# A GNN kernel: four selection matrices moved within VectorE's turn, and 208 scatters moved one stage later

### What does this kernel compute?

```python
# per edge: a hidden row of 256 from the source's row and the edge's 32 features,
# a layer norm with gain and bias, a GELU, and a sum at the destination
h_agg = beta * msg_sum          # third layer
def mp(h):                      # fourth layer: sums by source
    agg = jax.ops.segment_sum(h[col], row, num_segments=n)
    return jax.nn.relu(agg / deg[:, None])
```

### What was edited?

The four selection matrices of a group are no longer all built in the last loop of VectorE's turn. Two are built right after the scaling, the other two behind the first two sums; in the places that come free the inverse square root takes a second step. The signal that the four matrices are ready is given behind the second sum instead of behind the fourth. BESIDE falls from 416 to 208, so that a scatter follows every second group of gathers, and the 208 others go ahead of pass 2's gathers (448 instead of 240).

```diff
-LATER_PARTS = {2: 240, 3: 100, 4: 140}
+LATER_PARTS = {2: 448, 3: 100, 4: 140}
 NOW = 6 * CHUNK
-BESIDE = 1 * T // 4
+BESIDE = T // 8
...
                     last.then_inc(z_free, 1)
+                    def choice(c):
+                        return v.tensor_scalar(cols(sel[b], c), iota, loc[:, bass.ds(q * 4 + c, 1)], None, ALU.is_equal)
+
+                    choice(0)
+                    choice(1)
                     chain = iter(())
                     if inside(q + 1):
                         dve.wait_ge(squares, q + 2)
...
                         if inside(q - 1):
                             add_sum(1 - b, c, pair[0][:, :], 2).then_inc(sum_stored, 1)
                         take(chain)
-                        one = v.tensor_scalar(cols(sel[b], c), iota, loc[:, bass.ds(q * 4 + c, 1)], None, ALU.is_equal)
+                        if c == 0:
+                            choice(2)
+                        elif c == 1:
+                            choice(3).then_inc(sel_ready, 1)
+                        else:
+                            take(chain)
                         if inside(q - 1):
                             dve.wait_ge(sum_stored, 4 * (q - 1) + c + 1)
-                    one.then_inc(sel_ready, 1)
```

### What does the profiler show before the change?

How to read it: one execution, slowest core, us unless ns; L and a number is a source line. 1 busy time by engine, 2 the same in 40 slices (tenths; PEclk the granted TensorE clock), 3 DMA queues, 4 the chain that set the end, 5 groups by cost and what they waited for, 6 DMA issues and landing times. The chain is left out here.

```text
span 17988.1 us, 257664 instructions
## 1 busy us (share of the span) xinstructions
PE 10876.0 (60%) x55629; PEld 8569.4 (48%) x55629; DVE 10827.8 (60%) x39352; ACT 2575.9 (14%) x6436; POOL 12619.2 (70%) x13124
## 2 busy tenths in 40 slices
PE   3444454888888438888777775344446777644444
PEld 1111110777777325555566665333335666633333
DVE  7767796888888777777544445444445444344444
ACT  0000000444444214444300000000000000000000
POOL 4777677677777727777777777677755777767775
PEclk7555555999999769999855555555555555555555
DMA  3111110233333211222322224222232222322224
GB/s 118 37 40 37 38 43 25 85 89 88 89 88 89 46 40 50 50 50 50 60 52 52 52 52 74 60 52 52 52 56 63 52 52 52 50 59 52 52 52 70
DMA packets 912575, 1045.38 MB, mean 58 GB/s; under 512 B 451104, under 2 KB 720296, under 8 KB 909602
## 3 DMA queue, kind: packets, MB, share of 16 engines
q0 software_dynamic: 446464, 793.91, 19.6%
q1 hardware_dynamic: 463586, 242.56, 4.8%
q10 hardware_dynamic: 2240, 6.40, 0.1%
HBM read 909.11 MB, written 132.86 MB: 58 GB/s over the span
## 5 line engine op out<-in xcount | busy, mean ns | idle before, releaser
L1525 DVE TENSOR_TENSOR acc<-acc,pair 128x128 f32 (+1 forms) x9984 | 3304.0, 331 | 4822.7 <-PE pair L973 3558.6
L973 PE MATMUL pair<-work 128*128 128x128 f32 x16640 | 3891.3, 408 | 3814.0 <-DMA work<-h_rows,idx 1673.0
L670 POOL DMA_INDIRECT work<-h_rows,idx x4992 | 4750.0, 952 | 1998.4 <-issue 1254.7
L973 PEld LDWEIGHTS pair<-work 128*128 128x128 f32 x16640 | 3368.1, 300 | 4102.1 <-issue 3476.5
L1514 DVE TENSOR_SCALAR work<-consts,loc 128x128 f32<-128x128 f32 x8320 | 1867.2, 299 | 865.1 <-DVE acc L1525 851.4
L670 POOL DMA_INDIRECT work<-l3a_rows,idx x1664 | 1576.5, 947 | 753.9 <-issue 389.8
L656 POOL DMA_INDIRECT work<-tab_p,idx x1664 | 1624.2, 976 | 676.0 <-issue 562.1
L636 POOL DMA_INDIRECT rec_d<-work,small x1568 | 1523.3, 971 | 682.5 <-issue 660.9
L670 POOL DMA_INDIRECT work<-l3b_rows,idx x1664 | 1578.2, 948 | 595.1 <-issue 389.8
L1009 PE MATMUL pair<-work,rel 128*128 128x512 bf16 x4992 | 1150.2, 380 | 0.0
L1111 PE MATMUL pair<-w1b,work 128*128 128x256 f32 x3328 | 1022.5, 389 | 164.0 <-ACT work L749 96.5
(11 more groups left out here) (257 smaller groups left out, 14043.0 us busy)
## 6 DMA issues: line engine op xcount, KB each, us to landing
work<-h_rows,idx POOLq DMA_INDIRECT x4992, 2.5
rec_d<-acc SPq DMA_DIRECT2D x8, 3762.0 KB, 44.8
acc<-rec_d SPq DMA_DIRECT2D x13, 2304.0 KB
work<-rec_d SPq DMA_DIRECT2D x208, 144.0 KB, 2.4
work<-tab_p,idx POOLq DMA_INDIRECT x1664
work<-l3a_rows,idx POOLq DMA_INDIRECT x1664, 2.6
work<-l3b_rows,idx POOLq DMA_INDIRECT x1664, 2.5
rec_d<-work,small POOLq DMA_INDIRECT x1568
```

Of the source, the lines that this page charges most:

```text
L670: pool.indirect_dma_start(out=ring_128[:, slot, :], out_offset=None, in_=TABLES[n][:, :], in_offset=bass.IndirectOffsetOnAxis(ap=idx[:, t: ...
L973: last = mm(pair[h][:, at + c * P:at + (c + 1) * P], ring_128[:, slot + c, :], cols(sel_p[s], c), start=True, stop=True)
L1525: return v.tensor_tensor(dst, dst, srcv, ALU.add)
```

### How fast was the old version?

| what | value |
|---|---|
| median of 3 runs | 17990.65 us (17979.29 to 17991.45) |
| the profiled execution's own time | 17989.88 us |
| its span | 17988.1 us |
| busy share of the span: PE, DVE, ACT, POOL | 60%, 60%, 14%, 70% |
| L645 scatters within the message pass | x416, mean 998 ns |
| L645 scatters after it | x480, mean 1055 ns |
| first of the 240 scatters in front of pass 2 starts | 5980.60 us |

### What was expected?

VectorE was taken to bound the message pass: 17990 us, less 35 us from its turn, plus 10 us for scatters overrunning stage 1, gave 17965 us. The range was 17920 to 18005 us, 8 times in 10.

### Did it help?

Change in run time: +0.25%.

The kernel became slower: 18036.76 us (median of 13 runs, 18031.86 to 18042.63) against 17992.44 us for the kernel before in the same comparison (13 runs), a ratio of 1.0025 with a 95% interval of 1.0018 to 1.0033. The profiled execution took 18033.66 us with a span of 18031.9 us, 43.8 us longer than before.

What follows compares the result with a forecast made beforehand.

Steps and rivals of the forecast that it cites:

- What sets the pace: Message pass: VectorE paces a group's 6.78 us; GpSimd needs 6.4 us, and TensorE's wait for the matrices is off the path.
- The earlier signal for the matrices: Message pass, TensorE: signalling the selection matrices earlier gains little by itself, since its hidden product then waits for VectorE's scaling.
- The overrun of the scatters: Stage 1: 448 scatters end near 6599 us, pass 2's gathers now start near 6588 us; gives back about 10 us.
- the sum over VectorE's turn: Message pass: 0.30 us less, 0.21 us more, net 0.09 us saved for each of 416 groups, 35 us.
- Its two terms: VectorE's turn: about 0.30 us less at its end; about 0.21 us more after the scaling, 0.40 us less 0.19 us hidden.
- the strongest way to the other side: Early matrices cost VectorE what they save while scatters overrun stage 1 by 15 to 25 us: 18010 us.

### Why was the prediction wrong?

The forecast was 17965 us, 25 us faster, and the kernel took 18036.8 us, 44 us slower than the one before.

**What sets the pace was right.** VectorE paces the message pass, and neither GpSimd nor TensorE does. With 208 scatters moved behind the pass and nothing else changed, a group of tiles took 6.77 us as before, and GpSimd's wait for the hidden product rose from 36.9 to 194.4 us in 1200 us. With the signal that starts TensorE's sums given later and nothing else changed, TensorE idled 0.61 instead of 0.47 us per group, and the time stayed (ratio 1.0001). The earlier signal for the matrices brought nothing that shows either: in the kernel after, TensorE's sums then waited for the other signal of the same turn, that the sums before are added, 0.66 us per group.

**The overrun of the scatters was about right and did not matter.** Forecast were scatters ending some 10 us behind stage 1, the dense stage between the message pass and pass 2, and 10 us lost. Moved alone, they overran it by 12.4 us, but 8.4 us of that came out of a wait that GpSimd has after its first 16 gathers of pass 2 (18.9 us before, 10.5 us then). The ratio was 1.0 (0.9991 to 1.0009).

**The step that failed is the sum over VectorE's turn, its work for one group of four tiles: 0.30 us less at its end, 0.21 us more after the scaling, net 0.09 us less.** It counted the data operations and took the gap of 0.54 us behind the last root step (the last of the ten small operations of an inverse square root) as unchanged, so that it left out what VectorE's instruction queue does between two turns. Its two terms came out near the estimate: from the start of the fourth sum to the end of the last root step it is 0.69 us where it was 1.02 us, and from the end of the scaling to the first sum 1.98 us where it was 1.75 us (means from 3300 to 5760 us), 0.33 us less and 0.23 us more. A third term was missing: with two root steps behind the third sum, the four sums spread over another 0.05 us (1.86 us from the first's start to the fourth's, where it was 1.80 us). So the time without the gap fell by 0.05 us, from 6.23 to 6.19 us, about half of what was forecast. And the gap from the last root step to the next turn's scaling grew from 0.54 to 0.69 us, which made it 0.10 us more per group, 43 us in 416 groups.

**The main cause is one wait, with its register instruction, that the new order left behind the last root step.** Each sum that is added to the totals is followed by a wait until it is stored. Before, the fourth of these waits, and the signal to TensorE that the sums are added, stood ahead of the two trailing root steps. In the new order both steps come ahead of them, so that VectorE's queue takes the register instruction that works out the wait's value, and the signal, when the engine has nothing more to do. With that one wait put between the two steps and all else as changed, a group took 6.77 us instead of 6.88 us and the ratio to the kernel before was 1.0003 (0.9994 to 1.0012) instead of 1.0025. With the new order alone and all scatters in their old places it was 1.0026. The wait itself was not long: in the turn at 5511.71 us the sum's record ends at 5512.13 us, ahead of the last root step's start at 5512.24 us, and in every turn from 3300 to 5760 us it ends at least 0.10 us ahead.

**What costs, wholly at three of the four boundaries between turns (the loop is unrolled by four), is the place of that register instruction in the queue, not the length of the wait.** The traces hold the queue's own records. In the kernel after, counted from the start of the last root step (medians), the register instruction starts at 0.014 us, the signal, whose instruction carries the wait, at 0.102 us, and the next register instruction at 0.21 us. With the wait moved ahead, the signal comes at 0.024 us and the next register instruction at 0.13 us, and from there to the scaling both kernels take the same time. So three of the four boundaries are 0.09 us longer than with the wait moved, for a register instruction whose record is 0.040 us long but whose successor starts 0.088 us after it. At the fourth, the first load behind the boundary that has neither load nor loop, another 0.10 us pass between the signal and the next register instruction (0.21 instead of 0.11 us), and why stays open.

The signal behind the last root step cost little by itself. In the kernel before, the queue waits for that step's end at each boundary with a load or the loop's jump, until 0.20 us behind its start. With the signal alone put there the next record starts at 0.20 to 0.21 us and the gap grows by less than 0.01 us; with the register instruction as well it starts at 0.30 us or later. Only the boundary with neither grew by 0.09 us for each of the two.

The Trainium skill ("Perfetto Trace Analysis", section "Per-engine timelines") says of an instruction that the sequencer handles alone that the profiler reports its execution only, and that the wait for a semaphore and the spread of its update are not in the profile. The trace agrees in part: the signal's record is 0.021 us with the wait on it and without, and the register instruction's is less than half of the 0.088 us that it takes up; but the queue instruction that waits for two semaphores, the scaling's among them, ahead of the next root step has a record of 1.22 us (median in the kernel after), which ends 0.046 us behind the end of the scaling, so that this wait is in the profile. The same section has an engine's own instruction wait in a queue of its own while the sequencer reads on, where one that the sequencer handles alone holds it up. By that, a wait on an instruction of the sequencer's own at a turn's end delays the next turn, and a wait on a root step would not; no run here put this wait on a root step itself.

**Even without that wait the new order gains nothing.** With it moved, a group took what it took before, 6.77 us: the shorter turn (6.19 against 6.23 us) is paid for by a gap of 0.58 against 0.54 us, with the signal that the sums are added still behind the last step. Two matrices built early fill a wait of 0.12 us and cost 0.21 us more after the scaling there; two taken away late save 0.31 us, and the sums' spread (0.06 us) and the longer gap (0.04 us) take back the rest. So what the prediction named as the strongest way to the other side, that the early matrices cost as much as they save, holds for this kernel, but it explains a gain that did not come and none of the 44 us lost. Moving independent work from one place of an in-order engine to another wins only what idle time it fills there, less the idle time that it uncovers where it was.

### What carries over to other kernels?

On an engine that sets the pace with short operations in a loop, what its instruction queue does alone (waits on register values, signals, register loads, the loop's jump) is part of the turn wherever no queued operation covers it: look at the gap from the last operation of a turn to the first of the next, position by position in the unrolled loop, before and after. When operations are moved, follow the waits and signals that stand between them too, and keep the register instruction of a wait that is soon met ahead of the last dependent operation, not behind it, where it cost 0.09 to 0.19 us a turn here. Relief for an engine that doesn't set the pace only became waiting there; before the change this can be read from whose idle time names another engine and whose names only itself.

### What did the runs show of the hardware that was not expected?

- One wait of VectorE's queue for a result that was already there by its record, moved with its register instruction from between the last two operations to behind them, made the four boundaries 0.09, 0.19, 0.09 and 0.09 us longer (0.13, 0.83, 0.53, 0.82 us became 0.22, 1.02, 0.62, 0.91 us). The register instruction has a record of 0.040 us, and the next record of the queue starts 0.088 us after it.
- A signal alone behind the last operation, in the kernel before, made the boundary with neither load nor loop 0.09 us longer (0.04 to 0.12 us) and the others by less than 0.01 us, where the queue waits for that operation's end until 0.20 us behind its start.
- The boundaries between turns are large altogether: 0.80 us where eight offsets are loaded (the load's record is 0.60 us), 0.52 us where the loop jumps back, and 0.04 us where there is neither. The mean of 0.54 us is 8% of a group's 6.77 us, six times what this change was forecast to gain.
